# Logits turned a step later, four expert buffers, a store in two parts, and forty unread products on TensorE around the last norm

**Profile.** How to read it: one execution, slowest core, us unless ns; L and a number is a source line. 1 busy time by engine, 2 the same in 40 slices (tenths; PEclk the granted TensorE clock), 3 DMA queues, 4 the chain that set the end, 5 groups by cost and what they waited for, 6 DMA issues and landing times.

```text
span 1109.2 us, 31073 instructions; the slowest of 8 cores (1101.9 to 1109.2 us)
## 1 busy us (share of the span) xinstructions
PE 903.6 (81%) x12953; PEld 589.4 (53%) x12953; DVE 606.6 (55%) x1115; ACT 594.4 (54%) x1058; POOL 523.7 (47%) x762
## 2 busy tenths in 40 slices
PE   6467978897897889878988998979889596987847
PEld 2134666676675667657766774333211255555723
DVE  4745655754565665557645645544412575456357
ACT  2445656664665676567556665737678152542230
POOL 5895368743666753587535353544610350430020
PEclk9998689998898999989879987989899655555558
DMA  4769687868968697888777764534442200000000
GB/s 104 178 132 153 150 193 124 160 122 181 153 142 142 122 160 171 162 154 145 141 124 148 137 134 114 130 99 123 111 120 47 56 1 1 1 1 1 1 0 10
DMA packets 216141, 120.58 MB, mean 109 GB/s; under 512 B 183408, under 2 KB 184736, under 8 KB 216002
## 3 DMA queue, kind: packets, MB, share of 16 engines
q1 hardware_dynamic: 216002, 118.60, 52.7%
HBM read 61.52 MB, written 10.89 MB: 65 GB/s over the span
## 4 chain that ended last, share of the span: by engine, by line
PE 43%; DVE 14%; ACT 13%; DMA 10%; issue 9%; POOL 6%; SPq 4%; ACTq 0%; DVEq 0%; POOLq 0%
PE bank L203 18%; PE bank L642 4%; DMA rows<-hidden 4%; DVE dev L904 4%; ACT dev L752 3%; PE bank L629 3%; PE bank L506 2%; ACT rows L811 2%; DMA scale<-rstd_dram 2%; POOL hidden L1149 2%; SPq L388 2%; PE bank L1406 2%; ACT squares L741 2%; DMA rstd_dram<-rstd 2%; DVE half_inv L886 2%
## 5 line engine op out<-in xcount | busy, mean ns | idle before, releaser
L1149 POOL TENSOR_TENSOR hidden<-dev,hidden 128x512 f16<-128x512 f32 x160 | 193.5, 1210 | 231.8 <-ACT hidden L758 229.9
L896 DVE TENSOR_SCALAR dev<-bank,bias 128x512 f32<-128x512 f32 x160 | 119.5, 747 | 169.7 <-PE bank L203 169.2
L752 ACT ACTIVATE dev<-dev,shift,gain 128x512 f32<-128x512 f32 x136 | 110.4, 812 | 172.1 <-DVE dev L904 171.2
L904 DVE TENSOR_TENSOR dev<-dev,scale 128x512 f32<-128x512 f32 x160 | 142.7, 892 | 80.8 <-DMA scale<-rstd_dram 80.1
L741 ACT ACTIVATE squares<-dev 128x512 f32<-128x512 f32 x144 | 89.4, 621 | 54.4 <-DVE dev L896 54.4
L203 PE MATMUL bank<-fwd_y,rows 128*128 128x52 f16 x1536 | 105.2, 229 | 16.1 <-DMA rows<-hidden 13.7
L203 PE MATMUL bank<-hidden,conv_w 128*128 128x512 f16 x384 | 117.7, 419 | 0.2 <-issue 0.2
L203 PE MATMUL bank<-inv_y,half_inv 104*128 104x256 f16 x768 | 117.5, 294 | 0.0
L203 PEld LDWEIGHTS bank<-inv_y,half_inv 104*128 104x128 f16 x768 | 98.9, 148 | 34.7 <-issue 10.9
L203 PEld LDWEIGHTS bank<-fwd_y,rows 128*128 128x128 f16 x1536 | 99.8, 168 | 21.2 <-DMA rows<-hidden 12.8
L506 PE MATMUL bank<-squares,mean_sel 128*32 128x64 f32 x2560 | 77.8, 247 | 39.6 <-ACT squares L741 36.8
(11 more groups left out here) (273 smaller groups left out, 1563.2 us busy)
## 6 DMA issues: line engine op xcount, KB each, us to landing
scale<-rstd_dram SPq DMA_DIRECT2D x160, 256.0 KB, 4.0
mix_w<-in_mix_w SPq DMA_DIRECT2D x16, 624.0 KB, 6.0
mix_w<-hidden SPq DMA_DIRECT2D x132, 64.0 KB, 2.0
rstd_dram<-rstd SPq DMA_DIRECT2D x160, 32.0 KB
spec_dram<-stage SPq DMA_DIRECT2D x32, 156.0 KB, 3.5
mixed<-spec_dram SPq DMA_DIRECT2D x16, 312.0 KB, 3.6
variants<-hidden SPq DMA_DIRECT2D x60, 64.0 KB, 2.0
rows<-hidden SPq DMA_TRANSPOSE x128
```

Of the source, the lines that this page charges most:

```text
L752: act.activation(chunk, chunk, ACT.Gelu if 1 <= P < LAYERS else ACT.Identity, bias=shift[:, P:P + 1], scale=gain[:, P:P + 1]).then_inc(s[" ...
L896: dve.tensor_scalar(dev_chunk(g, t), conv_bank(g, t)[:], 1 / W_SCALE, bias[:, P:P + 1], ALU.mult, ALU.add).then_inc(s["dev_ready"], 1)
L904: dve.tensor_tensor(d, d, scale[n % SCALES][:], ALU.mult).then_inc(s["normed"], 1)
L1149: pool.tensor_tensor(state[:, QCOLS + t * CHUNK:QCOLS + (t + 1) * CHUNK], dev_chunk(g, t), state[:, t * CHUNK:(t + 1) * CHUNK], ALU.subtra ...
```

**Starting point.**

- time, median of 3 runs: 1113.64 us (1109.49 to 1116.93)
- the profiled execution: 1110.98 us
- its span on the slowest core: 1109.2 us (all cores: 1101.9 to 1109.2)
- busy: TensorE / VectorE / ScalarE / GpSimd: 81% / 55% / 54% / 47%
- mean granted TensorE clock, by core: 0.814 to 0.840
- TensorE's share of the chain that ended last: 43%

**Computes.**

```python
h = tower(x)                          # 4 spectral layers, then fc1, gelu, fc2, gelu, fc3: one map per image
h = concat([cls_tok, h], 1)           # 65 tokens of 64 for each image
h = h + window_attention(layernorm(h))
h = h + top2_experts(layernorm(h))    # 8 experts, gelu hidden layer of 128
h = h + linear_attention(layernorm(h))
# the last layer
xf = layernorm(h)
H = gelu(xf @ W1 + b1)                # hidden layer of 256
probs = softmax(H @ Wg + bg)
assign = argmax(probs)
out = zeros_like(xf)
for e in range(8):
    y = H @ Wd[e] + bd[e]
    out = out + where(assign == e, probs[:, e:e + 1] * y, 0.0)
h = h + out
```

**Change tried.**

- In the tower's last slots the logits of the group before are turned at step 1 instead of step 0.
- `combine` becomes `weigh`, which multiplies a bank into one of four buffers, and `add_experts`, which sums two tiles at once by halving: 512, 256 and 128 elements a row instead of two strided reductions of 512. In the last stage the residual is added pair by pair.
- The output is stored in two parts, the first 8 tiles and the last 2.
- TensorE runs 30 products of 512 columns before the transposes of the last norm's result and 10 behind them, into a bank that nobody reads before it is written anew.

```diff
--- before.py
+++ after.py
@@ -712,7 +712,7 @@
                 spectral(g, t, 0)
                 spectral(g, t, 1)
                 if g > FORWARD:
-                    if t == 0 and g > FORWARD + 1:
+                    if t == 1 and g > FORWARD + 1:
                         turn_tokens(g - FORWARD - 2)
                     head(g - FORWARD - 1, pairs_at(t))
             if has_forward(g - 1) and has_last_modes(g - 1):
@@ -1340,9 +1340,10 @@
         sp.dma_start(area[0][64:64 + MEM, :].rearrange("p (b n) -> p b n", n=KEYS)[:, :, SEQ:],
                      io["mem_ident"].rearrange("p (b n) -> p b n", n=MEM)).then_inc(s["mem_in"], 16)
 
-        sp.wait_ge(s["stage_done"], 1)
-        sp.dma_start(out, hv).then_inc(s["out_done"], 16)
-        sp.wait_ge(s["out_done"], 16)
+        for t0, t1 in ((0, NT - 2), (NT - 2, NT)):
+            sp.wait_ge(s["stage_done"], t1 // 2)
+            sp.dma_start(out[:, t0:t1], hv[:, t0:t1]).then_inc(s["out_done"], 16)
+        sp.wait_ge(s["out_done"], 32)
 
     EARLY = (NIMG - QI) * SEQ // ROWS
     CHUNKS = [(f * 4, min(4, NT - f * 4)) for f in range(len(TURNS))]
@@ -1679,8 +1680,15 @@
             mm.then_inc(s["w_ps"], 1)
         pe.wait_ge(s["w_taken"], NG)
 
+        def keep_busy(n):
+
+            for _ in range(n):
+                nc.tensor.matmul(bank[7][:], STACKED["d_w1"][:, 0:HID], w16["d_wd"][0][:, 0:512], start=True, stop=True)
+
         pe.wait_ge(s["w_in_d"], w_count["d"])
+        keep_busy(30)
         turn_pe(pe, 3)
+        keep_busy(10)
         turned(pe, 3)
         pe.wait_ge(s["x_low"], 2)
         base = len(units)
@@ -2078,19 +2086,26 @@
         link(lambda: V.tensor_tensor(wgt, wgt, tmp, ALU.add))
         do(lambda: V.engine_nop(), "route_done")
 
-        def combine(t, ps, taken, yv=yv):
-
-            w = work[0:ROWS, (t % 2) * 512:(t % 2 + 1) * 512]
+        def weigh(t, j, ps):
+
+            w = (work, wide)[j // 2][0:ROWS, j % 2 * 512:(j % 2 + 1) * 512]
             do(lambda: V.tensor_tensor(t3(w), t3(ps[0:ROWS, :]), bc(wgt[:, t], D), ALU.mult), "y_taken")
+
+        def add_experts(t, j, taken, yv=yv):
+
             wait("y_taken", taken)
-            do(lambda: V.tensor_reduce(yv[:, t], w.rearrange("p (e d) -> p d e", e=EXPERTS), AX.X, ALU.add),
-               "y_sum")
+            w = (work, wide)[j // 2][0:ROWS, :].rearrange("p (t c) -> p t c", t=2)
+            for n in (4 * D, 2 * D):
+                link(lambda: V.tensor_tensor(w[:, :, 0:n], w[:, :, 0:n], w[:, :, n:2 * n], ALU.add))
+            do(lambda: V.tensor_tensor(yv[:, t:t + 2], w[:, :, 0:D], w[:, :, D:2 * D], ALU.add), "y_sum")
 
         for c, (t0, k) in enumerate(CHUNKS):
             wait("y_ps", EXPERTS * (c + 1))
             for j in range(k):
-                combine(t0 + j, bank[3 + j], t0 + j + 1)
-            wait("y_sum", t0 + k)
+                weigh(t0 + j, j, bank[3 + j])
+            for j in range(0, k, 2):
+                add_experts(t0 + j, j, t0 + j + 2)
+            wait("y_sum", (t0 + k) // 2)
             link(lambda: V.tensor_tensor(hv[:, t0:t0 + k], hv[:, t0:t0 + k], yv[:, t0:t0 + k], ALU.add))
             center(yv, hv, xv, slice(t0, t0 + k))
 
@@ -2204,9 +2219,12 @@
         do(lambda: V.engine_nop(), "route_done")
         for t in range(NT):
             wait("y_ps", EXPERTS * len(CHUNKS) + t + 1)
-            combine(t, bank[4 + t % 4], NT + t + 1, t3(y_last))
-        wait("y_sum", 2 * NT)
-        do(lambda: V.tensor_tensor(h[:], h[:], y_last, ALU.add), "stage_done")
+            weigh(t, t % 4, bank[4 + t % 4])
+            if t % 2 == 1:
+                add_experts(t - 1, (t - 1) % 4, NT + t + 1, t3(y_last))
+                wait("y_sum", (NT + t + 1) // 2)
+                do(lambda: V.tensor_tensor(hv[:, t - 1:t + 1], hv[:, t - 1:t + 1], t3(y_last)[:, t - 1:t + 1], ALU.add),
+                   "stage_done")
 
     s["y_sum"] = sem("t_y_sum")
     dve_program(None, dry=True)
```

**Predicted.** TensorE was taken to run the tail at half clock, waiting on VectorE's last norm; 4 + 0.7 + 3.1 + 3 = 10.8 us, less about a half: 10 off 1113.6, forecast 1103.5 us, range 1098 to 1109.

**Effect.** Change in run time: -1.3%.

The changed kernel takes 1097.69 us (median of 4, 1097.35 to 1099.13), the kernel before 1112.0 us beside it (1109.49 to 1116.93). The ratio is 0.9871, 95% interval 0.9838 to 0.9905: 14.3 us faster, just outside the range that was forecast.

A forecast was written before the change was run, and what follows sets the result against it.

The forecast's parts named there:

- The transposes: Logits' transposes wait 6.8 us for VectorE in four places; two move behind the next step's products, saving about 3 us.
- The second of the two waits: Second of two waits of the logits' transposes for VectorE, expected to move behind the next step's products; about 3 us together.
- The discount for new waits: Taken off the 10.8 us sum: about a half for waits that turn up elsewhere, leaving 10.
- The first expert stage: TensorE's five waits for freed banks, 2.7 us, nearly go and the final tile pair ends 0.6 us sooner; 3.1 us.
- The last stage's sum: VectorE saves about 0.7 us a pair, but TensorE sets the pace; the final pair, which alone counts, takes as long.
- The split store: Behind the last addition, should save some 0.7 us of 3.4 us.
- The forty products: In the wait for the last norm, they raise TensorE's clock for first layer, gates and first expert products; net 4 us.
- the condition that it then holds: If the raised clock holds, the 12 us gate layer shrinks by about 4 us, the first expert products up to 1.5.
- The fear that the ten would delay the first layer by 1.5 us: Behind the last norm's transposes, the ten products may still run at half clock and hold the first layer up 1.5 us.

**Why the prediction was right in direction and too small in size.**

The main cause of the 14.3 us is a sum of three gains in three places. The largest by time is that of the logits' transposes, moved a step later: with that alone the kernel took 0.9952 of the time before, 5.3 us less (5.0 in the traces, from the first group's last logits products to the last transposes). With the new expert sum and the split store alone it took 0.996, 4.4 us less (3.2 and 1.4 in the traces). The forty products bring 2.4 us by the traces (245.6 us from the last transposes to the end without them, 243.2 with them, median core). The three make 12.1 us, and the traces of the whole change show 12.0 in the median core. The product of the first two ratios, 0.9912, is near what the kernel with both and without the products measured (0.9915). The other 2 us up to 14.3 lie within the interval of the ratio (10.6 to 18.0 us), and no stretch that the change touches shows them: the part ahead of it, where the code is the same, took 722 to 733 us by core before and 719 to 728 after.

The forecast was 10 us off 1113.6; the gain was 4.3 us larger, and the kernel before measured 1.6 us less beside the changed one. Of the 4.3 us, 2.3 are the transposes, 0.7 the store and 0.1 the first expert stage, 0.8 was a discount already within the measured transposes, the products take 1.6 back, and 2 are those that no changed stretch shows. So that the time fell just below the range, and not near its lower end within it, is in part chance. The forecast's own sum slips too: 10.8 less a half is 10.3, and it went on with 10.

- **The transposes were forecast at about 3 us and measured 5.3.** This is the step that failed: the term priced TensorE's wait alone, as if the work behind it ran unchanged, and put nothing for the clock. On all eight cores the granted clock fell to 0.50 around the end of the first wait, and stayed there for 6.8 us of TensorE's work in the head (half as long on one core). With the transposes moved the stretch had a mean clock of 1.00 instead of 0.87 and took 20.1 us instead of 26.4, of which 3.3 us were idle time and 3.0 us the clock. The first wait was also read from one core: its 2.9 us was the shortest of the eight (2.9 to 4.5). The second of the two waits, 2.15 us, did not go as forecast, it grew to 3.3 to 6.3 us. The Trainium skill, page TensorE: Matmul & The Clock Gate (HAM oscillation), describes such a wait that drops the clock and makes the work behind it start slow; the windows here agree (3.6 us of waiting, then 6.9 us at 0.51).
- **The discount for new waits was right in kind.** 0.8 us was taken off; the stretch around the second transposes grew from 19.4 to 19.9 us with the transposes moved alone, and to 20.5 in the whole change. It is not the price of moving them there: with the second transposes put back a step the stretch took 22.7 to 24.2 us. TensorE arrives sooner, and VectorE's copy of the logits still stands behind a transfer of the norm's scales that SyncE issues behind 12 copies for the head.
- **The first expert stage was forecast at 3.1 us and measured 3.2.** TensorE's waits for freed banks fell from 2.7 to 0.5 us, and the last pair of tiles is summed sooner. The new sum saves VectorE 0.55 us a pair of tiles, not 0.7: two reductions of 1.02 us each became three additions of 1.5 us together.
- **The last stage's sum brings VectorE nothing at the end, as forecast.** From TensorE's last product to the end of the last addition it took 2.6 us before (1103.16 to 1105.79) and 2.6 after (1090.78 to 1093.34).
- **The split store was forecast at 0.7 us and measured 1.4.** Behind the last addition it took 3.4 us to the end before (260 KB) and 2.05 after (52 KB); the large part was issued 3.5 us before the last addition ended, while the last pair was still being summed. The Trainium skill, page DMA: Bandwidth & Descriptors (Anatomy of one DMA), gives about 2.0 us as the part of a transfer that does not shrink with its size, for transfers that GpSimd issues; this one is SyncE's, and the 2.05 us left here are near it.
- **The forty products were forecast at 4 us and measured 2.4.** Thirty before the norm's transposes and ten behind them fit into the wait, and they raise the clock, as forecast. What failed is the condition that it then holds: raised by the thirty, it fell on every core before the first layer began, and raised by the ten it lasted most of the first layer and was back at 0.50 before the gates were done. First layer to first expert product went from 11.8 to 9.1 us in the median core, and on the slowest core of the changed kernel only to 10.8. The fear that the ten would delay the first layer by 1.5 us came true only in part: 0.8 us on the slowest core, 0.45 in the median core with the ten alone.

The times of the kernels with a part left out are blunter than the traces. Without the forty products it was 4.9 us above the changed kernel (2.4 in the traces), and with the second transposes put back a step 7.2 us (2.7 in the traces). A part of the latter may be a granted clock of 0.81 on cores of one die, which the trace of that kernel has and that of the changed kernel has not, and a part of both that the changed kernel's 0.9871 came out low. No run here decides it.

**What to carry to other kernels.**

A wait of TensorE such as the 2.9 to 4.5 us here is to be priced with the clock that it costs behind it: look at the granted clock of the windows behind the wait, on several cores, before saying what its removal is worth; here the two were about equal. Unread products belong directly ahead of the dense work that is to profit, and no further than the clock lasts: by the traces, ten behind the last wait did what forty did. And when an operation is moved so that one wait goes, the next wait in the same chain is to be followed to its own releaser, which may be a transfer that comes no sooner.

**What the runs showed that was not expected.**

A busy TensorE is not one that keeps its clock. On core 3 of the changed kernel it was busy 7.40 of 7.40 us in the gates, nearly all products of 8 columns in float32 with four of 208 columns between them, and the clock stood at 0.50 throughout, having fallen from 1.00 as they began. On the other seven cores it stayed at 1.00 about twice as long, into the gates, and fell there. Without the forty products the same layer and gates took 11.8 us on all cores, to within 0.1 us; with them 8.4 to 10.8 us, since the cores differ in when the clock rises and falls. So a change of the clock's course adds spread between the cores as well as speed, and the slowest core sets the time.

The granted clock of a core at work was not always 0.50 or 1.00 either. In the profiled execution of the kernel with the second transposes put back a step it stood at 0.81 on the four cores of one die, for about 140 us on each, with drops to 0.50 between: on two of them earlier in the tower, on the other two in the head. Through the stretch around the first transposes it was 0.81 on those two and 1.00 on the six other cores. The profiled execution of the kernel with thirty of the forty products alone has the same level on the four cores of the other die. From the first group's last logits products to the last transposes the two cores took 134 us, the six others 125 to 127.
